# ScalarE's order of weight rounding and activation rounding in the first 512 outputs of the second feed-forward product

## The diff under test

In each step ScalarE issues `round_w` of the tile two steps later before the activation roundings of the step, and no longer behind them. The instructions are the same. From the seventeenth step on `round_w` is alone in the loop, and the order is as it was.

```diff
         square_h(NFC - 1)
         round_w(129)
         for j in range(62):
+            round_w(130 + j)
             if j < 16:
                 for k3 in (4 * j + 1, 4 * j + 3):
                     e.wait_ge(v_qt, k3 + 1)
...
             if j == 1:
                 e.wait_ge(v_bd, 9)
                 e.activation(out=ms, in_=ms, func=AF.Sqrt, bias=cst[:, 1:2]).then_inc(a_bd)
-            round_w(130 + j)
```

## The program it belongs to

```python
def activation_quant(x):
    scale = 127.0 / jnp.clip(jnp.max(jnp.abs(x), axis=-1, keepdims=True), EPS, None)
    return jnp.clip(jnp.round(x * scale), -128, 127) / scale
def weight_quant(w):
    scale = 1.0 / jnp.clip(jnp.mean(jnp.abs(w)), EPS, None)
    return jnp.clip(jnp.round(w * scale), -1, 1) / scale
def bitlinear(x, w):
    xn = rmsnorm(x)
    return jnp.einsum('bsi,oi->bso', activation_quant(xn), weight_quant(w))
h = jax.nn.silu(bitlinear(x, w1)) * bitlinear(x, w2)
return bitlinear(h, w3)
...
x = x + ga * attention(layernorm(x) * (1 + ca) + sa)
x = x + gb * ffn(layernorm(x) * (1 + cb) + sb)
```

## Where the time went without the edit

| what | value |
|---|---|
| time, median of 3 runs | 2925.0 us (2920.7 to 2995.24) |
| the profiled execution: its time / its span | 2922.48 us / 2920.9 us |
| busy, share of the span: PE | 2502.3 us, 86% |
| DVE | 1889.1 us, 65% |
| ACT | 1448.4 us, 50% |
| POOL | 808.7 us, 28% |
| chain that ended last, by engine | DVE 27%, issue 20%, PE 19%, DMA 18%, ACT 11% |
| first sixteen steps of the product | about 2377 to 2577 us |

### One profiled run, no edit

The page is one execution under the profiler, slowest core; times in us unless marked ns, Lnnn a source line. Parts: engine busy times, 40 slices in busy tenths (PEclk is TensorE's granted clock), DMA queues, the critical chain, the costliest instruction groups (busy, mean ns, idle before and its releaser), DMA issues.

```text
span 2920.9 us, 41019 instructions; the slowest of 8 cores (2894.6 to 2920.9 us)
## 1 busy us (share of the span) xinstructions
PE 2502.3 (86%) x14000; PEld 1239.4 (42%) x14000; DVE 1889.1 (65%) x2268; ACT 1448.4 (50%) x1773; POOL 808.7 (28%) x685
## 2 busy tenths in 40 slices
PE   0278898889989987669699999999999967799998
PEld 0234444445545544334344444444444432244443
DVE  4554667767767766658867777777777766654343
ACT  0123555555555554423566666666666645543432
POOL 1024555555656545600012222222222200000000
PEclk9989999999999999979899999999999978899999
DMA  9954777887787788653367767767777642264663
GB/s 181 210 143 104 189 193 214 218 209 211 201 213 198 204 231 218 132 145 126 116 227 227 229 226 235 228 229 217 221 234 235 223 153 73 87 191 143 214 202 115
DMA packets 155949, 552.25 MB, mean 189 GB/s; under 512 B 17360, under 2 KB 25168, under 8 KB 150112
## 3 DMA queue, kind: packets, MB, share of 16 engines
q1 hardware_dynamic: 136160, 465.73, 48.4%
q0 software_dynamic: 19584, 83.89, 17.5%
HBM read 612.71 MB, written 20.74 MB: 217 GB/s over the span
## 4 chain that ended last, share of the span: by engine, by line
DVE 27%; issue 20%; PE 19%; DMA 18%; ACT 11%; POOL 1%; another core or an unknown queue 1%; SPq 1%; DVEq 1%; ACTq 0%; POOLq 0%
DMA absr<-w 8%; ACT wld L1094 7%; DVE tern L822 6%; DMA wld<-w 6%; DVE nm L693 6%; PE PA L1348 5%; PE PC L1170 3%; DVE ptr L683 3%; PE PC L1177 3%; PE PC L1348 2%; PE PB L1348 2%; DVE qt L897 2%; DVE ubuf L866 2%; DVE hff L831 2%; DMA mring<-wmc 2%
## 5 line engine op out<-in xcount | busy, mean ns | idle before, releaser
L822 DVE TENSOR_SCALAR tern<-wld 128x1024 bf16<-128x1024 f32 x384 | 374.3, 995 | 481.1 <-ACT wld L1094 363.9
L1094 ACT ACTIVATE wld<-wld,cst,rws 128x1024 f32<-128x1024 f32 x384 | 462.0, 1233 | 214.4 <-DMA wld<-w 213.1
L1038 ACT ACTIVATE pex<-PA,nm 128x2048 bf16<-128x2048 f32 x128 | 252.1, 1969 | 443.3 <-DVE nm L696 425.7
L1310 PE MATMUL PA<-q,tern 128*128 128x512 bf16 x2048 | 449.8, 381 | 4.9 <-DVE du L797 4.9
L513 POOL TENSOR_TENSOR sqacc<-sqacc,ubuf 128x1024 f32<-128x1024 f32 x64 | 195.9, 3061 | 706.0 <-ACT ubuf L1103 706.0
L1177 PE MATMUL PC<-h_sb,wrg 128*128 128x512 bf16 x1536 | 354.4, 385 | 17.3 <-DMA wrg<-wk 9.6
L1348 PE MATMUL PA<-tern,hff 128*128 128x512 bf16 x1024 | 265.6, 419 | 62.2 <-ACT hff L1124 60.2
L693 DVE TENSOR_REDUCE nm<-PA 128x1 f32<-128x2048 f32 x128 | 291.8, 2280 | 34.9 <-PE PA L1227 34.9
L1310 PEld LDWEIGHTS PA<-q,tern 128*128 128x128 bf16 x2048 | 200.8, 98 | 248.7 <-issue 8.6
L1170 PE MATMUL PC<-wvb,h_sb 128*128 128x512 bf16 x1024 | 243.0, 394 | 18.0 <-DMA wvb<-wv 18.0
L1177 PEld LDWEIGHTS PC<-h_sb,wrg 128*128 128x128 bf16 x1536 | 151.5, 99 | 202.9 <-issue 30.4
(11 more groups left out here) (192 smaller groups left out, 3274.4 us busy)
## 6 DMA issues: line engine op xcount, KB each, us to landing
wld<-w SPq DMA_DIRECT2D x512, 512.0 KB, 5.1
absr<-w SPq DMA_DIRECT2D x256, 512.0 KB, 7.0
wrg<-wmr POOLq DMA_DIRECT2D x64, 512.0 KB, 11.0
mring<-wmc POOLq DMA_DIRECT2D x8, 2048.0 KB, 47.0
xrg<-x SPq DMA_DIRECT2D x16, 1024.0 KB, 12.1
wrg<-wk POOLq DMA_DIRECT2D x16, 512.0 KB, 10.3
wrg<-wq POOLq DMA_DIRECT2D x16, 512.0 KB, 12.7
wvb<-wv POOLq DMA_DIRECT2D x16, 512.0 KB, 7.6
```

What stands on the lines that cost most here:

```text
L822: e.tensor_scalar(out=part(tn, hf, 1024), in0=part(wld, ring_of(tau, hf) % 4, 1024), scalar1=MAGIC, scalar2=-1.0, op0=ALU.subtract, op1=AL ...
L1038: e.activation(out=part(pex, u % 2, 2048), in_=PA[:, :], func=AF.Exp, bias=nm[:, 4 + u % 4:5 + u % 4], scale=SCALE_S, accum_out=lsum[:, u ...
L1094: e.activation(out=part(wld, n % 4, 1024), in_=part(wld, n % 4, 1024), func=AF.Identity, scale=rws[:, col:col + 1], bias=cst[:, 2:3]).then ...
L1310: i = e.matmul(part(us[f % 2], th, 512), part(tn, kc, 128), q12[:, kc * OWN + th * 512:kc * OWN + (th + 1) * 512], start=(kc == 0), stop=( ...
```

## A guess before measuring

VectorE and ScalarE bound the first sixteen steps at 12.49 us; a two-step loop of 20.9 us saves 2.1 us on 15 to 17 steps, 32 to 36 us. From about 2922 us: 2887 us, range 2868 to 2903.

## Timing with the edit

Change in run time: -1.5%.

| | before | after |
|---|---|---|
| median of all runs | 2956.73 us (2920.7 to 2995.24, 4 runs) | 2881.01 us (2870.85 to 2887.22, 4 runs) |
| profiled execution: its time / its span | 2922.48 / 2920.9 us | 2870.85 / 2869.3 us |
| stage: first matmul of step 0 to first of step 16 | 2377.28 to 2577.17: 199.9 us | 2369.06 to 2526.71: 157.7 us |
| ahead of the stage | 2377.3 us | 2369.1 us |
| behind it, to the end of the span | 343.7 us | 342.6 us |

The ratio of the times is 0.9849, 95% interval 0.9807 to 0.9892. It leaves out slow executions, of which the median of before contains two (2988.47 and 2995.24 us). Of 2922.5 us the ratio makes a gain of 44 us, with 32 to 56 us in the interval.

What follows compares the result with a forecast made beforehand.

Steps and rivals of the forecast that it cites:

- the forecast 32 to 36 us: First sixteen steps of the second feed-forward product: some 15 to 17 step times, each 2.1 us less, give this gain.
- VectorE and ScalarE, and not TensorE, set the step before: First sixteen steps, second feed-forward product: VectorE's step recurs every 12.49 us; TensorE starts only after waiting 4.03 us for ScalarE.
- The forecast's parts of this step: Of 12.49 us: VectorE's quantising 6.3, ScalarE's tail 2.6, ternary passes 2.5, after 3.73 of waiting for weight rounding.
- the place in the order costs, and not only the work: In these steps, rounding the weight tile while VectorE quantises removes VectorE's wait for it, 68.2 us over the stage.
- a new loop: Over two steps: ternary 2.5, quantising 6.3, ScalarE 2.6, TensorE's step; 18.3 us at the faster rate, 20.9 at the slower.
- TensorE's slow step: TensorE's step after a 4 us pause: first sixteen matmuls take 6.22 instead of 3.62 us, so 9.5 us.
- VectorE alone, 8.8 us a step: With the wait gone, VectorE's own work in these steps: quantising 6.3 plus ternary passes 2.5 us.
- The 50 us named for TensorE at its full rate: The gain if TensorE ran these steps at full rate: about 50 us; the slower rate was expected.
- TensorE is gapless behind the stage: After the first sixteen steps TensorE has no gaps, so the whole 32 to 36 us reaches the kernel's end.
- The way to a slower kernel: ScalarE waits for weight tiles before roundings TensorE needs; arrivals some 5 us late give 2940 us; slower by over 2%: 0.01.

## Afterwards

### Why the prediction was right in its mechanism and small in its size

The main cause of the measured outcome: in each of the first sixteen steps VectorE waited for ScalarE's weight rounding, which stood behind activation roundings that themselves waited for VectorE. That wait was 68.2 us in the profile before, and with the order changed it is gone; a new wait of 29.7 us, of the ternary passes for TensorE, took part of its place. The stage fell from 199.9 to 157.7 us, 42.2 us. The ratio of the times, 0.9849 (0.9807 to 0.9892), or 32 to 56 us, agrees with it, but holds the forecast 32 to 36 us as well at its edge, so the size is judged by the stage.

- *That VectorE and ScalarE, and not TensorE, set the step before*: right. With half of TensorE's matmuls left out of the kernel before, its steps stayed at 12.48 us (12.49 with all); the stage took 195.6 us, shorter only by its last step. (The forecast's parts of this step overlap: the 2.6 us of ScalarE's tail lie within the 3.73 us of waiting, and 6.3, 3.7 and 2.5 make the 12.5.)
- *That the place in the order costs, and not only the work*: right. With the weight rounding cut to 64 of 1024 columns in the old order the stage took 179.0 us, and VectorE still waited 2.92 us a step; the new order with all the work took 157.7 us.
- *That a new loop closes, in which the ternary passes wait until TensorE has left the buffer, that steps pair up and that a pause of over 4 us stays before each pair*: right. The profile after has a slow step, a fast one and a pause of 4.1 us, and 29.7 us in which the ternary passes wait for TensorE. A fourth ternary buffer in the changed kernel, with all the work kept, took the pairs away: steps of 8.14 us, a stage of 130.3 us, 2860.38 us in all and 0.9745 (0.9705 to 0.9785) of the time before.
- *The size, 32 to 36 us, from 15 to 17 steps that each save 2.1 us because a pair lasts 20.9 us*: this is the step that failed, and it was too small: the stage gained 42.2 us. Sixteen steps at half of 20.9 us are 167.2 us; the stage took 157.7. About half of the difference is the pair. The first seven took 20.2 us on average ((2510.51 - 2369.06) / 7): the first three 19.6 to 19.8, the next four 20.5 to 20.7. The forecast gave TensorE's slow step 9.5 us, from a single row in which the sixteen matmuls after a pause took 6.22 us. Over the sixteen steps of the trace before they took 5.11 to 6.49 us, 5.75 on average, and 5.75 again in the eight slow steps after, so that the slow step is some 9.0 us. The rest of the loop took about 11.2 and not 11.4 us. The other half is the last pair, to which the sum gave 20.9 us as well: nothing is quantised behind it, no pause follows, and it took 16.2. Seven times 0.7 us and once 4.7 make up the difference. (The 2.1 us is also rounded up: 12.49 less 10.45 is 2.04.)
- *VectorE alone, 8.8 us a step*: too long; it is 8.14 us, as the changed kernel shows with half of TensorE's matmuls left out and with a fourth ternary buffer. The 2.5 us for the ternary passes had been read where ScalarE's two roundings paced them; unpaced they take 2.0 us, and quantising takes 6.1 and not 6.3. The 50 us named for TensorE at its full rate, with the loop still closed, no run tests: with the fourth buffer the stage is 69.6 us shorter than before, but there the loop is open.
- *That TensorE is gapless behind the stage, so that all of its gain reaches the end*: right. From the stage's end to the end of the span it is 343.7 us before and 342.6 us after, and TensorE's matmuls wait only 2.7 and 1.6 us in it.
- *The way to a slower kernel, ScalarE held by late weight tiles*: it did not come. From 2370 to 2524 us the profile after has no wait of ScalarE for a tile.

The slow steps go with TensorE's clock: after, behind a pause of 4.1 us the sixteen matmuls took 5.3 to 6.2 us, without one 3.6. Over the first 6.0 us of the slow step at 2448.90 the granted clock was 0.58, mostly the lower of its two levels (1.2 GHz), and over the first 3.6 us of the step behind it 1.00, the upper one (2.4 GHz). From 2400 to 2500 us it rose from 0.80 to 0.85 with the change and to 0.98 with four buffers. The Trainium skill, in "TensorE: Matmul & The Clock Gate", section "HAM oscillation — how this bites in real kernels", tells of a loop whose bursts of matmuls are parted by waits and each start at the lower clock. The trace after agrees for the steps behind pauses of 4.1 us; waits of 1.07 us, with four buffers, left the rate whole.

The profiled spans differ by 51.6 us, but 8.2 of these lie ahead of the stage, where the programs do the same. VectorE's first multiply of the stage scattered from 2359.9 to 2381.2 us over the six profiles.

### What to carry to other kernels

In an in-order engine, work for a later step that needs nothing from this one belongs ahead of the instructions that wait for this step; behind them it joins their wait, whatever its own length. When such a wait goes, look at the next one before summing the gain: which buffer will its producer find still in use, and by which step. And take an instruction group's duration from where nothing paces it: the ternary passes read 2.5 us where ScalarE fed them and took 2.0. Where one row's duration scatters, as here the sixteen matmuls after a pause did from 5.1 to 6.5 us, put the mean of all its rows into the sum.

### What the runs showed of the hardware

The pause that costs TensorE its rate is not sharp in these rows. Pauses of 1.07 us left it whole (3.61 us for sixteen matmuls, granted clock 1.00 from 2420 to 2500 us with four buffers). Pauses of 4.0 to 4.2 us, in the kernels before and after and in the one before with its weight rounding cut to 64 columns, never did (5.2 to 6.3 us). In the last of these kernels two successive steps after nearly equal pauses went both ways (timeline; granted clock 0.68 and 1.00 in these matmuls):

```profile
2437.51 5.25 PE L1349 MATMUL PA<-tern,hff 128*128 128x512 bf16 x16 [2.40 <-ACT hff L1125]
...
2448.66 3.61 PE L1349 MATMUL PA<-tern,hff 128*128 128x512 bf16 x16 [2.44 <-ACT hff L1125]
```

The same ScalarE instruction took 425 ns with 64 columns, in that kernel, and 1226 ns with 1024, in the changed one (means of the stage): a sixteenth of the columns, a third of the time.
